# Layer 0 attention: turning the probabilities by DMA transpose instead of on TensorE

**Profiler page.** The page is one execution under the profiler, slowest core; times in us unless marked ns, Lnnn a source line. Parts: engine busy times, 40 slices in busy tenths (PEclk is TensorE's granted clock), DMA queues, the critical chain, the costliest instruction groups (busy, mean ns, idle before and its releaser), DMA issues.

```text
span 1218.8 us, 20009 instructions
## 1 busy us (share of the span) xinstructions
PE 1139.7 (94%) x6808; PEld 921.6 (76%) x6808; DVE 857.1 (70%) x2383; ACT 562.9 (46%) x1413; POOL 576.7 (47%) x431
## 2 busy tenths in 40 slices
PE   7998899999999999269999999999999999999998
PEld 5786677777777777247788888888888888888886
DVE  7976576667667575566767677767676867676777
ACT  4435455455455443215553545445535444454343
POOL 5767655253546230435743643625436336355241
PEclk9999999999999999669999999999999999999999
DMA  7265663534544320530110200201102002011021
GB/s 254 99 208 174 180 175 114 173 93 134 154 124 139 105 70 1 207 119 27 52 35 1 81 7 19 70 1 46 43 1 78 10 18 69 2 44 44 1 87 70
DMA packets 47589, 101.39 MB, mean 83 GB/s; under 512 B 6017, under 2 KB 14849, under 8 KB 47489
## 3 DMA queue, kind: packets, MB, share of 16 engines
q1 hardware_dynamic: 47488, 100.11, 27.3%
HBM read 85.40 MB, written 14.68 MB: 82 GB/s over the span
## 4 chain that ended last, share of the span: by engine, by line
PE 34%; DVE 9%; ACT 6%; POOL 4%; issue 3%; DMA 1%; DVEq 0%; ACTq 0%; POOLq 0%
PE c_gp L144 8%; PE c_gp L146 8%; PE c_gp L145 8%; ACT c_pr L1434 5%; DVE c_cross L1530 3%; PE c_gp L1374 3%; POOL c_w_l L1672 2%; PE c_s_ps L1347 2%; PE c_t_ps L1364 2%; DVE c_p_l L1569 1%; PE c_gp L1378 1%; DVE c_pr L1562 1%; DMA c_w_raw<-in_w 1%; DVE c_q_rot L1537 1%; POOL c_q_rot L1682 1%
## 5 line engine op out<-in xcount | busy, mean ns | idle before, releaser
L144 PE MATMUL c_gp<-xnT_h,c_w_h 128*128 128x512 f32 x384 | 155.9, 406 | 8.8 <-POOL c_w_l L1672 8.8
L145 PE MATMUL c_gp<-xnT_l,c_w_h 128*128 128x512 f32 x384 | 152.9, 398 | 0.0
L146 PE MATMUL c_gp<-xnT_h,c_w_l 128*128 128x512 f32 x384 | 152.8, 398 | 0.0
L1672 POOL TENSOR_TENSOR c_w_l<-c_w_raw,c_w_h 128x512 fp32r<-128x512 f32 x80 | 103.4, 1298 | 71.1 <-ACT c_w_h L1409 71.1
L1434 ACT ACTIVATE c_pr<-c_pr,c_negm 128x128 f32<-128x128 f32 (+1 forms) x256 | 113.0, 443 | 40.3 <-DVE c_negm L1552 40.0
L738 ACT ACTIVATE a_pr<-a_pr,a_negm 128x128 f32<-128x128 f32 (+1 forms) x256 | 98.9, 449 | 55.9 <-DVE a_negm L871 55.9
L1682 POOL TENSOR_TENSOR c_q_rot<-c_q_rot,c_cross 128x512 f32<-128x512 f32 x64 | 82.7, 1292 | 82.1 <-DVE c_q_rot L1537 82.0
L877 DVE TENSOR_TENSOR a_pT_l<-a_t_ps,a_pT_h 128x384 f16<-128x384 f32 x128 | 71.1, 556 | 59.9 <-ACT a_pT_h L744 57.1
L1530 DVE TENSOR_TENSOR c_cross<-c_gp,c_sin 64x512 f32<-64x512 f32 x160 | 110.2, 689 | 4.1 <-PE c_gp L146 0.5
L144 PE MATMUL c_gp<-c_w_h,c_oT_h 128*128 128x512 f32 x256 | 105.0, 410 | 8.3 <-DVE c_v_l L1541 8.1
L1552 DVE CUSTOM_DVE_ANT_0 c_pr<-c_s_ps,c_causal 128x128 f32<-128x128 f32 (+1 forms) x256 | 73.8, 353 | 40.2 <-PE c_s_ps L1347 39.9
(11 more groups left out here) (174 smaller groups left out, 3107.5 us busy)
## 6 DMA issues: line engine op xcount, KB each, us to landing
c_w_raw<-in_w SPq DMA_DIRECT2D x80, 256.0 KB, 2.6
a_qkT<-qs SPq DMA_DIRECT2D x128, 128.0 KB, 4.0
a_raw_z<-in_gu_z SPq DMA_DIRECT2D x14, 512.0 KB, 4.5
a_raw_w<-in_gu_w SPq DMA_DIRECT2D x14, 512.0 KB, 3.6
a_raw_s<-in_gu_s SPq DMA_DIRECT2D x14, 512.0 KB, 4.0
qs<-a_qs_h SPq DMA_DIRECT2D x16, 256.0 KB, 2.5
qs<-a_qs_l SPq DMA_DIRECT2D x16, 256.0 KB, 2.3
a_raw_z<-in_dn_z SPq DMA_DIRECT2D x7, 512.0 KB, 4.4
```

Of the source, the lines that this page charges most:

```text
L144: pe.matmul(out, lh, rh, start=(k == ks[0]), stop=False)
L145: pe.matmul(out, lh, rl, start=False, stop=False)
L146: last = pe.matmul(out, ll, rh, start=False, stop=(k == ks[-1]))
L1672: pool.tensor_tensor(w_l[:, u, :], w_raw[:, n % RAW, :], w_h[:, u, :].bitcast(F32), ALU.subtract).then_inc(w_lo, 1)
```

**Old kernel.**

| what | us |
|---|---|
| time, median of 3 | 1222.0 (1221.33 to 1224.58) |
| time of the profiled execution | 1220.82 |
| its span | 1218.8 |
| TensorE busy | 1139.7 (94%) |
| VectorE busy | 857.1 (70%) |
| ScalarE busy | 562.9 (46%) |
| GpSimd busy | 576.7 (47%) |

**Computes.**

```
q = layer_norm(clip(xn @ Wq)); k = layer_norm(clip(xn @ Wk)); v = clip(xn @ Wv)
scores = q @ k.T / 4 + slope[head] * (key - query);  scores[key > query] = -1e30
probs  = softmax(scores)
s      = (probs @ v) @ Wout.T
g      = silu(down(silu(xn @ gate) * (xn @ up)))     # int4 weights, dequantised in the kernel
x      = x + s * g                                   # layer 1 follows in the same form
```

**Modification.** The exponentials in SBUF are split there: ScalarE casts a pair's 768 columns to f16, VectorE subtracts that from them and writes the low part. ScalarE then issues one DMA transpose of the 128 x 1536 f16 tile into `pT`, from SBUF to SBUF. The values of a pair come three steps behind its scores instead of two, and the drain has four steps. The bank of the transposes goes to the ring of feed-forward banks, which has five.

```diff
-GB = 4
+GB = 5
...
-        pT_h = sb("pT_h", [P, 2, 2, 3 * P], F16)
-        pT_l = sb("pT_l", [P, 2, 2, 3 * P], F16)
+        p16 = sb("p16", [P, 2, 2, 2, 3 * P], F16)
+        pT = sb("pT", [P, 2, 2 * 2 * 3, P], F16)
-        t_ps = ps("t_ps", [P, 512])
...
             def values(i):
-                pe.wait_ge(pT_lo, 2 * i + 2)
+                pe.wait_ge(p_turned[i % 2], 16 * (i // 2 + 1))
...
-            for s in range(NS + 3):
+            for s in range(NS + 4):
                 if s < NS:
                     scores(s)
                 fill(s, 0)
-                if 0 <= s - 1 < NS:
-                    turn_probs(s - 1, 0)
                 fill(s, 1)
-                if 0 <= s - 2 < NS:
-                    values(s - 2)
+                if 0 <= s - 3 < NS:
+                    values(s - 3)
                 fill(s, 2)
-                if 0 <= s - 1 < NS:
-                    turn_probs(s - 1, 1)
...
-            def turned_hi(i, e):
-                act.wait_ge(p_turned, 2 * i + e + 1)
-                if i >= 2 and e == 0:
-                    act.wait_ge(pv_done, i - 1)
-                act.copy(pT_h[:, i % 2, e, :], t_ps[:, 0:3 * P]).then_inc(pT_hi, 1)
+            def probs_hi(i):
+                act.wait_ge(exped, 4 * i + 4)
+                if i >= 2:
+                    act.wait_ge(p_turned[i % 2], 16 * (i // 2))
+                act.copy(p16[:, i % 2, 0, :, :], pr[:, i % 2, :, :]).then_inc(p_hi, 1)
+
+            def turn_probs(i):
+                act.wait_ge(p_lo, i + 1)
+                if i >= 2:
+                    act.wait_ge(pv_done, i - 1)
+                act.dma_start_transpose(pT[:, i % 2, :, :],
+                                        p16[:, i % 2, :, :, :].rearrange("p h e n -> p (h e n)")).then_inc(p_turned[i % 2], 16)
...
-            for s in range(NS + 3):
-                if 0 <= s - 2 < NS:
-                    turned_hi(s - 2, 1)
+            for s in range(NS + 4):
+                if 0 <= s - 1 < NS:
+                    probs_hi(s - 1)
                 if s < NS:
                     exps(s, 0)
                     exps(s, 1)
                 for p in range(3):
-                    if p == 1 and 0 <= s - 1 < NS:
-                        turned_hi(s - 1, 0)
+                    if p == 2 and 0 <= s - 1 < NS:
+                        turn_probs(s - 1)
...
             def mask(i, e):
                 if i >= 2:
-                    dve.wait_ge(p_turned, 2 * (i - 1))
+                    dve.wait_ge(p_hi, i - 1)
+                    dve.wait_ge(p_lo, i - 1)
...
-            def turned_lo(i, e):
-                dve.wait_ge(pT_hi, 2 * i + e + 1)
-                dve.tensor_tensor(pT_l[:, i % 2, e, :], t_ps[:, 0:3 * P], pT_h[:, i % 2, e, :], ALU.subtract).then_inc(pT_lo, 1)
+            def probs_lo(i):
+                if i >= 2:
+                    dve.wait_ge(p_turned[i % 2], 16 * (i // 2))
+                dve.wait_ge(p_hi, i + 1)
+                dve.tensor_tensor(p16[:, i % 2, 1, :, :], pr[:, i % 2, :, :], p16[:, i % 2, 0, :, :], ALU.subtract).then_inc(p_lo, 1)
```

More of the change, by code:

```diff
@@ L150, in plan_layer0 @@
 def plan_layer0():
-    pe = [[[] for _ in range(3)] for _ in range(NS + 3)]
+    pe = [[[] for _ in range(3)] for _ in range(NS + 4)]
     ffn = []
@@ L194, in plan_layer0 @@
     for b in range(B):
-        s = 16 * (b + 1) + 3
-        where = ((s, 2), (s + 1, 0), (s + 1, 1), (s + 1, 2)) if b < B - 1 else ((NS + 2, 2),) * 4
+        s = 16 * (b + 1) + 4
+        where = ((s, 2), (s + 1, 0), (s + 1, 1), (s + 1, 2)) if b < B - 1 else ((NS + 3, 2),) * 4
         for at, (j, part) in zip(where, ((0, 0), (0, 1), (1, 0), (1, 1))):
             outs.setdefault(at, []).append(("OUT", b, j, part))
-    tail = {(NS, 0): 1, (NS, 1): 2, (NS, 2): 1, (NS + 1, 0): 1, (NS + 1, 1): 1, (NS + 1, 2): 1, (NS + 2, 1): 1}
-    for s in range(NS + 3):
+    tail = {at: 1 for at in ((NS, 0), (NS, 1), (NS, 2), (NS + 1, 0), (NS + 1, 1), (NS + 1, 2), (NS + 2, 0), (NS + 2, 2))}
+    for s in range(NS + 4):
         for p in range(3):
@@ L204, in plan_layer0 @@
                 put_other(at, ("R", B - 1, (1, s), 0))
-            if p == (0 if s == NS + 2 else 2) and s % 4 == 2 and s >= 6:
-                put_other(at, ("OT", (s - 6) // 4, 0, 0))
+            if p == (0 if s == NS + 3 else 2) and s % 4 == 3 and s >= 7:
+                put_other(at, ("OT", (s - 7) // 4, 0, 0))
             if s >= NS:
@@ L318, in layer0 @@
                                     "whole", "qs_hi", "qs_lo", "v_hi", "v_lo"))
-        s_done, masked, exped, p_turned, pT_hi, pT_lo, pv_done = (
-            sem("a_" + n) for n in ("s_done", "masked", "exped", "p_turned", "pT_hi", "pT_lo", "pv_done"))
+        p_turned = [sem(f"a_p_turned{i}") for i in range(2)]
+        s_done, masked, exped, p_hi, p_lo, pv_done = (
+            sem("a_" + n) for n in ("s_done", "masked", "exped", "p_hi", "p_lo", "pv_done"))
         den_inv, o_done, oT_hi, oT_lo, s_copied = (
@@ L652, in scores @@
                 last.then_inc(s_done, 1)
[L654 to L660, removed]
             def values(i):
@@ L677, in values @@
                         for m, key in blocks:
-                            for a, v in ((pT_h, v_h), (pT_h, v_l), (pT_l, v_h)):
+                            for hl, v in ((0, v_h), (0, v_l), (1, v_h)):
                                 n += 1
-                                last = pe.matmul(o_ps[:, col:col + VW], a[:, i % 2, e, m * P:(m + 1) * P],
+                                last = pe.matmul(o_ps[:, col:col + VW], pT[:, i % 2, 6 * hl + 3 * e + m, :],
                                                  v[:, b * SK + key, h, :], start=(n == 1), stop=(n == 3 * len(blocks)))
@@ L960, in _ @@
             dve.wait_ge(rel_loaded, 16)
-            for s in range(NS + 3):
-                if 0 <= s - 2 < NS:
-                    turned_lo(s - 2, 1)
+            for s in range(NS + 4):
                 if s < NS:
@@ L966, in _ @@
                     mask(s, 1)
+                if 0 <= s - 1 < NS:
+                    probs_lo(s - 1)
                 if s == 0:
@@ L970, in _ @@
                 for p in range(3):
-                    if p == 1 and 0 <= s - 1 < NS:
-                        turned_lo(s - 1, 0)
-                    if p == 2 and s % 4 == 1 and s >= 5:
+                    if p == 2 and s % 4 == 2 and s >= 6:
                         normalise(s // 4 - 1)
```

**Effect.** Slower: a run takes 4.0% more time than it did.

The changed kernel is slower: 1.0402 times the time of before, 95% interval 1.0365 to 1.0438. By the median of before in these runs, 1223.3 us, that is 1272 us, 49 us more. (The median of all its four runs is 1283.2 us, 1270.5 to 1300.6; two of them fell in a slower state, and the ratio leaves them out.) The profiled execution took 1274.8 us, its span is 1272.8 us.

The account below looks back on a forecast made before the run. The prediction took TensorE to set the pace in layer 0's attention loop. It counted 46 us saved less 14 us given back, 32 us net, for 1190 us, range 1170 to 1310 us.

Parts of the forecast that it names:

- 46 us saved on TensorE: Layer 0's attention loop: 32 us from removed f32 transposes, plus TensorE's idling ahead of them; together 46 us.
- 14 us given back: Layer 0's attention loop: 6 us for its end, 8 us for ScalarE's stalls and weight loads slowed by traffic.
- TensorE's pace: Layer 0's attention loop: TensorE is busy 49.68 of 50 us from 300 to 350 us, so removed work counts fully.
- the moved work on VectorE: Attention loop: VectorE's subtractions (71.1 us) stay, one of 768 columns in place of two of 384; counted as nothing.
- ScalarE's stalls from the issue: Attention loop: ScalarE issues the transposes; its stalls, with weight loads slowed by the traffic, cost 8 us.
- The landing: Attention loop: a transpose lands in 4 to 6 us, mostly hidden by some 1.3 steps, about 6.5 us, before its wait.
- The last transpose of the loop: End of the attention loop: one more step behind, the last transpose has little to cover it; 6 us given back.
- The rival: Attention loop: a transpose outlasts a step, 7 us against 5.6, costing 90 us, so 1312 us; slower by over 0.3%: 0.41.

**Why the prediction was wrong.**

The prediction was 1190 us, in a range of 1170 to 1310 us: 46 us saved on TensorE and 14 us given back. The kernel took 1272 us by the ratio: inside the range, but slower than before where a gain was forecast.

- **TensorE's pace and the gain.** That TensorE sets the pace, and that work taken from it counts, was right. The size was off: with the transposes taken out and no DMA in their place the kernel took 1197.0 us, a gain of 26 us and not 46. TensorE's busy time fell by 41 us there and its wait of 15.5 us for VectorE's low part was gone, but it now waited 18.2 us for VectorE's masks and 6.3 us for the normalised values, which it had not done before. The term missed is the moved work on VectorE, counted as nothing: the subtraction took 93.0 us in that run in place of 71.1. That it alone makes TensorE wait is argued, not tested.
- **What is given back. This is the step that failed:** ScalarE's stalls from the issue, with the loads slowed, were put at 8 us; they are most of the 75 us that the DMA transposes cost against that run. **The main cause of the measured outcome is that ScalarE issues the transposes; no wait for a landing is needed for the loss**: with the 64 transposes issued by ScalarE at the same places, but waited for by neither the values nor the casts, the kernel took 1270.9 us, as the changed one; with those unread transposes issued by SyncE it took 1215.9 us, at DMA engines nearly as full. In the changed kernel an issue holds ScalarE for 1.46 us in the median and up to 10.09 us, and the exponentials of the next pair stand behind it. Moving the issue frees ScalarE and also puts loads and transposes on one queue; no run tells these two apart.
- **How the cost splits.** Against the 1197.0 us without transposes: ScalarE kept busy for 2.3 us a step, no transfer at all, 30 us; the unread transposes issued by SyncE, 19 us; unread transposes issued by ScalarE, 74 us. (The two runs with transfers also have one buffer less for the normalised values.) So 25 us are neither part by itself, and what makes them is open. That SyncE's issues hold up ScalarE's fits one issue of 7.85 us that lies over eight of SyncE, but not the longest, 10.09 us, which lies over none, at a DMA share of 1.22. With those loads left out after the first two octets the kernel took 1218.4 us and the longest issue 3.4 us, but that takes away their issues and their traffic together.
- **The landing.** Put at 4 to 6 us and mostly hidden. It is 6.4 us in the median and up to 21.9, and TensorE waited for it for 26.6 us, ScalarE for 62.4. Yet a third buffer and one more step of distance took TensorE's wait to 1.1 us and left the ratio at 1.0371 (1.031 to 1.0432). It is a second limit beside the first: in the changed kernel with only the issue moved to SyncE, which issues late behind its own waits, TensorE waited 57.5 us for transposes and ScalarE 157.8, and the time was 1255.5 us, only 17 us better.
- **The last transpose of the loop**, put at 6 us given back: its issue came at 527.9 us, and from 505 to 545 us TensorE waited for no transpose.
- **The rival** named in the prediction, that issuing and moving a transpose takes longer than a step, so that ScalarE stands and TensorE waits for the values, was given 1312 us. That ScalarE stands is what was found. But the median landing of 6.4 us is shorter than the new step of 6.8 us, which still grew by 0.8 us, and the small pieces it blamed were not the reason: plain copies in as many pieces took 1223.2 us. Its 90 us came from a step of 5.6 us before, where the values of the kernel before ran at 5.9; with that, a step of 7 us gives 1292 us.

The Trainium skill, "DMA: Bandwidth & Descriptors", section "Issuing engines are not separate DMA queues", says that the sequencer's time to start a DMA is usually small beside the DMA itself. Here the median issue is 1.46 us beside a landing of 6.4 us, but the longest is 10.09 us, and it is paid by an engine with a place in the loop's chain: moving it was worth 55 us with unread transposes.

TensorE also lost some speed while it had less to do: the same instructions kept it busy for 1099.0 us in the run without transposes and for 1119.3 us in the changed kernel. The 672 products of the gate and up weights took 101.7 + 94.3 + 94.1 = 290 us against 278 before. The clock granted from 150 to 200 us was 0.80 where it had been 1.00; after TensorE had started nothing since 149.9 us, it was 0.50 from 154 to 160 us, the lower of its two levels (1.2 and 2.4 GHz):

```profile
L588 PE MATMUL a_gp<-xnT_h,a_gu_h 128*128 128x512 f32 x224 | 101.7, 454 | 5.5 <-POOL a_gu_l L426 5.5
...
L589 PE MATMUL a_gp<-xnT_l,a_gu_h 128*128 128x512 f32 x224 | 94.3, 421 | 0.0
L590 PE MATMUL a_gp<-xnT_h,a_gu_l 128*128 128x512 f32 x224 | 94.1, 420 | 0.0
```

**What to carry to other kernels.**

Charge a DMA to the engine that issues it: read the time of the issue on that engine's sequencer, not only the bytes and the landing, and ask what stands behind it in program order; a transpose of 384 KB held its issuer for 1.3 to 10 us. Before naming a reason for a long issue, look at the longest ones beside the other engines' issues and the DMA share: the longest here had no other issue beside it, and full DMA engines. Taking a stall away by moving the issue to an engine that itself waits in order can turn it into a late issue: look for the next limit before counting on the whole gain.

**What the hardware showed.**

- A DMA transpose of 128 x 1536 f16 makes 1,568 packets (100,352 / 64), and 64 of them take 187 us of all sixteen engines: 25.17 MB in 187 us, some 135 GB/s. Plain copies in as many packets took 139 us, copies in rows of 3072 bytes 80 us (6.6% of 1209.1).
- A sequencer's issue of 384 KB on ScalarE: on average 0.47 us for a copy in long rows, 0.72 us in small pieces, 2.28 us for an unread transpose and 1.29 us at least.
- VectorE's subtraction with both inputs in SBUF takes 0.95 us at its shortest, and up to 3.15. Its times in the changed kernel (ns min/median/max), and two of them in the run without transposes, with GpSimd's timeline of that run after them:

```profile
L875 DVE TENSOR_TENSOR a_p<-a_pr,a_p x64: 950/959/3153, 101.4 to 525.2; 128x768 f16<-128x768 f32 x64
```

```profile
250.24 0.95 DVE L869 TENSOR_TENSOR a_p<-a_pr,a_p 128x768 f16<-128x768 f32 x1
...
254.10 2.63 DVE L869 TENSOR_TENSOR a_p<-a_pr,a_p 128x768 f16<-128x768 f32 x1
```

```profile
250.27 3.17 POOL L423 TENSOR_TENSOR a_raw_s<-a_raw_w,a_raw_s 128x1024 f32<-128x1024 f32 x1
253.51 2.41 POOL L426 TENSOR_TENSOR a_gu_l<-a_raw_s,a_gu_h 128x1024 fp32r<-128x1024 f32 x1
```

The long one began 0.59 us after a GpSimd operation had (253.51); the short one began 0.03 us before one (250.27). In the changed kernel all 26 subtractions of more than 1 us lie over a GpSimd operation, and 32 of the 38 shorter ones over none. The subtraction of before, from PSUM, took 556 ns on average for half the columns: two of them take 1.11 us, more than the 0.96 us of the median now. So the 88.2 us in place of 71.1 come from the long ones alone. The Trainium skill, "SBUF — State Buffer", section "Who interferes with whom", says that a VectorE instruction with two SBUF inputs contends with a GpSimd instruction that reads SBUF; these 26 agree.
